# A state-space stage in which the rows of B and C come to every partition by broadcast transfers from memory, with the softplus work in two halves

## The chip, the cores and the metric

The kernel runs on one core of a Trainium2 chip. The metric is the device time of one execution in microseconds (us). The core has five engines that run their own instruction streams and meet at semaphores: TensorE (PE in the profile, PEld for its weight loads), VectorE (DVE), ScalarE (ACT), GpSimd (POOL) and SyncE (SP, which here issues transfers).

## The reference, cut to what matters

The whole program is a six-stage network on x of 8 x 64 tokens and 512 features: a cross attention (A), an RWKV block (B), two mixtures of experts (C, F), a second cross attention (D) and a selective state-space model (E). Every stage adds its result to x. The change lies in the fifth, E:

```python
def _forward(x, W_in, conv_w, conv_b, W_x, W_dt, b_dt, A_log, D, W_out):
    xv = x @ W_in                                   # 512 -> 1024 channels
    ...                                             # causal convolution over 4 taps
    xv = jax.nn.silu(xv)
    ssm = xv @ W_x                                  # 32 + 16 + 16 columns
    dt_raw = ssm[..., :DT_RANK]
    Bp = ssm[..., DT_RANK:DT_RANK + D_STATE]
    Cp = ssm[..., DT_RANK + D_STATE:]
    delta = jax.nn.softplus(dt_raw @ W_dt + b_dt)
    A = -jnp.exp(A_log)
    dA = jnp.exp(delta[..., None] * A)
    dBx = delta[..., None] * Bp[:, :, None, :] * xv[..., None]
    ...                                             # h[t] = dA[t] * h[t-1] + dBx[t]
    y = jnp.einsum('bldn,bln->bld', h, Cp)
    y = y + xv * D
    return y @ W_out
```

## The kernel before

The stages run one after the other, and each engine's program is written out by hand: every engine executes its own list in order, and a wait on a semaphore holds all that stands behind it on that engine.

In stage E the 1024 channels lie on the partitions in 8 blocks `c` of 128, and the 512 tokens (`N`) lie along the free axis. `e_ssm` holds `ssm` turned: 64 partitions (32 of dt, 16 of B, 16 of C) by 512 tokens, and ACT writes it from PSUM. The scan needs each row of B and C on all 128 partitions, since every channel multiplies by the same row. Before, PE makes these copies: a matmul with one column of the identity, broadcast to 128 columns, against `e_ssm` (line 1017 through the helper at 481), one per row, 24 rows in all: 8 rows of B (the others are folded into diagonals, below) and 16 of C. ACT copies each out of its bank (`rows_of`, line 1503, through the helper at 1107) to `e_B` and `e_C`.

These matmuls go through a ring of four PSUM banks, `ringS` (banks 4 to 7): PE waits until a bank is emptied, fills it, and ACT takes the fills in their order. The same ring carries, ahead of the rows, the 8 products `dt_raw @ W_dt` and, in the third group of rows, the transposes of the first scan input (`turned_inputs(0, ...)`, line 1010).

Delta is made in four pairs `p` of channel blocks, 1024 columns each. ACT adds the bias, takes the absolute value (line 1493, `dt_arg`) and exp of its negative (`small_exp`, line 1485, `dt_exp`); DVE's `cut` (lines 2423 and 2424) splits it at 1/64 (`dt_cut`); ACT's `logs` takes a square and Ln (lines 1500 and 1501, `dt_ln`); DVE's `softplus` puts delta together and multiplies it with xv (lines 2430 to 2434, `delta_made`). Identity, Abs and Copy need no table of their own; Sigmoid, Exp and Ln sit in different tables of ACT, and a change between them is an ACT_TABLE_LOAD.

The scan runs in 64 steps `j`: for each block c (j // 8), 8 steps `m` of two states each. A step is one TENSOR_TENSOR_SCAN of DVE over 1024 columns (line 2460). Its decay comes from ACT (`decays(j)`, line 1525). Its input comes in even steps from POOL (`drive(j)`, line 1656, which needs `delta_made` and the rows of B), in odd steps from PE (`inputs(j)`, line 1043: matmuls against diagonals that POOL makes at line 1641). The states are weighed with the rows of C by POOL (m in 1, 3, 4, 5, 7, line 1667) or DVE (m in 0, 2, 6, line 2469), and PE sums them in the bank `Y_BANK` (`y_sums`, line 1065). For odd j, `decays` waits for `delta_made` of 4. Three places tie the scan to PE's list: `all_emptied(ringS, ringV)` stands ahead of `inputs(1)`; `y_sums(j - 3)` stands behind `inputs(j)`; and `inputs(3)` waits for the scan of step 1 (`h_made`). Once per block PE also turns the next block's input, which ACT copies to `e_dxT` (line 1543), and multiplies the finished one by W_out (`project`, line 1028).

SP's queue has nothing to issue between the small weights of this stage (lines 2649 and 2650) and the first weights of stage F, which wait for `brows_free` at the end of stage E's scan.

Of the kernel before, what the change touches and what calls it, by code (L numbers as in the profile page):

```python
# [15 lines left out]
P = 128  # L16
# [98 lines left out]
def perceiver_kernel(nc, t, stages="ABCDEF"):  # L115

    with ExitStack() as ctx:
# [254 lines left out]

        e_row_at = {}

        def e_rows_in(which, j):

            return e_row_at[which, 2 * (j % STEPS) + 1]

# [70 lines left out]

        rows_summed = sem("rows_summed")  # L450
        pe_inputs, diag_made, dx_turned, dxT_made = sem("pe_inputs"), sem("diag_made"), sem("dx_turned"), sem("dxT_made")
        y_taken, picked, inputs_made = sem("y_taken"), sem("picked"), sem("inputs_made")
# [19 lines left out]
        def _(pe):  # L472
# [514 lines left out]
            def stage_e():  # L987
# [24 lines left out]

                for g in range(NS // G):
                    for which, first, n_rows in (("B", 0, 2), ("C", NS, 4)):
                        for n in range(G * g, G * g + n_rows):
                            group(ringS, lambda k: ps[:, k, :],
                                  [(ident[0:S, RANK + first + n:RANK + first + n + 1].broadcast_to([S, P]), e_ssm[0:S, :])])
                            e_row_at[which, n] = fillsS.n
                    if g == 2:
                        pe.wait_ge(delta_made, 1)  # L1020
                        ringS.fill(turned_inputs(0, ringS.claim(pe)))

                all_emptied(ringS, ringV)
# [70 lines left out]
        def _(act):  # L1094
# [368 lines left out]
            def stage_e():  # L1463
# [22 lines left out]

                for p in range(4):
                    for c in (2 * p, 2 * p + 1):
                        from_bank(e_de[:, c, :], whole, ACT.Identity, bias=col("b_dt")[:, c:c + 1])
                    if p:  # L1490
                        small_exp(p - 1)
                    act.wait_ge(ringS.emptied, takes.n)
                    nc.scalar.activation(e_pair(e_dA, p), e_pair(e_de, p), ACT.Abs).then_inc(dt_arg, 1)
                small_exp(3)
                act.wait_ge(neg_a, 2)
                nc.scalar.activation(e_ln_cut, e_cut, ACT.Ln, bias=1.0)
                def logs(p):
# [3 lines left out]
                    nc.scalar.activation(e_pair(e_dA, p), e_pair(e_dA, p), ACT.Ln, bias=1.0).then_inc(dt_ln, 1)  # L1501

                def rows_of(g):

                    for n in range(G * g, G * g + 2):
                        from_bank(e_B[:, N * (n // 4 * 2 + n % 2):N * (n // 4 * 2 + n % 2 + 1)], whole, ACT.Copy)
                    for n in range(G * g, G * (g + 1)):
                        from_bank(e_C[n // 8][:, N * (n % 8):N * (n % 8 + 1)], whole, ACT.Copy)

                def decays(j):  # L1510
# [15 lines left out]
                    ins.then_inc(da_made, 1)  # L1526

                logs(0)
                logs(1)
                rows_of(0)  # L1530
                logs(2)
                rows_of(1)
                logs(3)
                decays(0)
                rows_of(2)
                from_bank(e_dxT[:, 0, :], whole, ACT.Copy)
                rows_of(3)
                for j in range(1, 8 * STEPS):
# [50 lines left out]
        def _(pool):  # L1589
# [43 lines left out]
            def stage_e():  # L1633
# [11 lines left out]
                def drive(j):  # L1645

                    c = j // STEPS
                    if j < 4:
                        pool.wait_ge(delta_made, j + 1)
                    if j < STEPS:  # L1650
                        pool.wait_ge(ringS.emptied, e_rows_in("B", j))
                    if j >= 4:
                        pool.wait_ge(h_made, j - 3)
                        pool.wait_ge(hc_pool, e_weighed(j - 4)[0])
                    dx = e_dx[:, c:c + 1, :].broadcast_to([P, 2, N])
                    nc.gpsimd.tensor_tensor(e_h[:, 2 * (j % 4):2 * (j % 4) + 2, :], dx,
                                            e_rows_of("B", j).rearrange("p (n k) -> p n k", n=2),
                                            ALU.mult).then_inc(inputs_made, 1)

                def weigh_states(j):  # L1660

                    pool.wait_ge(h_made, j + 1)
                    if j < STEPS:
                        pool.wait_ge(ringS.emptied, e_rows_in("C", j))
                    if j >= 4:
# [86 lines left out]
        def _(dve):  # L1752
# [645 lines left out]
            def stage_e():  # L2398
# [36 lines left out]

                for p in range(4):
                    cut(p)
                for p in range(4):
                    softplus(p)

# [6 lines left out]
                for j in range(8 * STEPS):  # L2447
# [15 lines left out]
                    if not by_pool:  # L2463
                        dve.wait_ge(h_made, j + 1)
                        if j < STEPS:
                            dve.wait_ge(ringS.emptied, e_rows_in("C", j))
                        if j >= 4:
# [17 lines left out]
        def _(sp):  # L2485
# [159 lines left out]
            if "E" in stages:  # L2645
                sp.wait_ge(slot_free, 5)
                load(28, t["wE"], 4096)
                sp.wait_ge(ln_rows, NT * NORMS.index("E") + 1)
                sp.dma_start(e_wx, t["wx"].rearrange("p (c n) -> p c n", c=8)).then_inc(stage_w_in, 16)
                sp.dma_start(e_wdt[0:RANK], t["wdt"]).then_inc(stage_w_in, 16)  # L2650
            if "F" in stages:
                def up(q):
# [110 lines left out]
```

## Time and profile before

| | |
|---|---|
| time of three runs | 2331.04, 2333.87, 2336.32 us (median 2333.87) |
| the profiled execution's own time | 2334.33 us |
| its span in the trace | 2332.1 us |
| mean granted TensorE clock | 0.923 of full speed |
| PE, DVE, ACT, POOL busy | 88%, 53%, 41%, 26% |
| stage E | about 1799 us to 2116 us of the span |

Start times are counted from the start of the span. The 2.2 us between the span and the time lie outside the trace. A row of a timeline is one instruction or a run of like ones on one engine; "PEclk" is the clock that TensorE was granted, in parts of its full speed (1.00 is 2.4 GHz, 0.50 is 1.2 GHz). The busy shares are means over six stages with different limits, so the rows further on are of stage E alone.

### The profile page before, as it was taken

To read this page: it belongs to the slowest core of one execution; us is meant where nothing else is said; L and a number is where in the kernel's file an instruction comes from. 1 tells how busy PE (TensorE), PEld (TensorE's weight loads), DVE (VectorE), ACT (ScalarE), POOL (GpSimd) and SP (SyncE) were. 2 spreads that over 40 slices of the span, in tenths; PEclk is the share of its full clock that TensorE was granted. 3 is DMA by queue.
4 is the path that set the end of the run, shared out by engine and by line. 5 is a ranking of instruction groups with operands and counts; after the bars stand their busy time and mean duration, and the time that the engine had idled before them with its cause. 6 is when DMAs were issued, how large, how long until landed. Compare 5 with 4: busy or idle time off the path is not lost.

```text
span 2332.1 us, 31061 instructions
## 1 busy us (share of the span) xinstructions
PE 2045.5 (88%) x12588; PEld 1204.2 (52%) x12588; DVE 1239.9 (53%) x2319; ACT 963.4 (41%) x1559; POOL 612.9 (26%) x260
## 2 busy tenths in 40 slices
PE   6989898988989898749889789679998999993896
PEld 3555454555555555324467567434444346562774
DVE  4555464545464545996454424332332469994464
ACT  3444444444453533425136446411112554441573
POOL 3163535344352620000010100000000328882001
PEclk9999999999999999879889999879998859996898
DMA  7020202202020202211268578745961000005795
GB/s 284 1 85 1 85 23 63 59 27 72 15 86 1 61 1 95 86 72 38 111 249 337 209 275 357 289 149 189 338 230 70 6 0 1 1 1 220 261 365 195
DMA packets 77452, 292.11 MB, mean 125 GB/s; under 512 B 6528, under 2 KB 37504, under 8 KB 64304
## 3 DMA queue, kind: packets, MB, share of 16 engines
q1 hardware_dynamic: 64496, 262.35, 30.4%
q10 hardware_dynamic: 10256, 19.40, 2.3%
q0 software_dynamic: 2560, 8.39, 1.1%
q8 instruction: 100, 1.64, 0.3%
q14 instruction: 40, 0.33, 0.0%
HBM read 275.18 MB, written 18.87 MB: 126 GB/s over the span
## 4 chain that ended last, share of the span: by engine, by line
PE 70%; DVE 9%; ACT 7%; DMA 6%; POOL 4%; issue 3%; SPq 1%; ACTq 0%; POOLq 0%; DVEq 0%
PE ps L481 35%; PE ps L764 10%; PE ps L1065 5%; ACT arena L1177 3%; PE ps L1043 3%; PE ps L916 3%; DMA wbuf<-in_ctxT 2%; PE ps L571 2%; PE ps L559 2%; PE ps L879 2%; PE ps L723 2%; POOL arena L1606 2%; DVE arena L1826 1%; PE ps L587 1%; PE ps L1028 1%
## 5 line engine op out<-in xcount | busy, mean ns | idle before, releaser
L481 PE MATMUL ps<-arena,wbuf 128*128 128x400 f16 (+2 forms) x1792 | 394.2, 373 | 11.5 <-issue 6.7
L481 PE MATMUL ps<-wbuf,arena 128*128 128x512 f16 (+2 forms) x1400 | 348.4, 404 | 5.2 <-DVE arena L1826 4.5
L481 PEld LDWEIGHTS ps<-arena,wbuf 128*128 128x128 f16 (+1 forms) x1792 | 192.4, 111 | 193.1 <-issue 89.4
L1606 POOL TENSOR_TENSOR arena<-arena,cols 128x1601 f32<-128x1601 f32 x64 | 181.4, 2856 | 355.4 <-DVE small L1863 354.8
L1826 DVE SCALAR_TENSOR_TENSOR arena<-ps,arena 128x512 f16<-128x512 f32 (+2 forms) x236 | 140.2, 631 | 225.2 <-ACT arena L1130 225.2
L481 PEld LDWEIGHTS ps<-wbuf,arena 128*128 128x128 f16 (+2 forms) x1400 | 147.4, 109 | 182.8 <-issue 40.7
L1826 DVE SCALAR_TENSOR_TENSOR wbuf<-ps,wbuf 128x400 f16<-128x400 f32 (+3 forms) x256 | 138.0, 576 | 175.8 <-ACT wbuf L1130 175.1
L1130 ACT ACTIVATE wbuf<-ps 128x400 f16<-128x400 f32 (+3 forms) x256 | 121.2, 510 | 197.9 <-PE ps L481 195.2
L1107 ACT ACTIVATE arena<-ps 128x512 f32<-128x512 f32 x136 | 86.7, 638 | 274.3 <-PE ps L481 162.2
L1130 ACT ACTIVATE arena<-ps 128x512 f16<-128x512 f32 (+2 forms) x236 | 117.8, 549 | 182.7 <-PE ps L481 182.6
L481 PE MATMUL ps<-arena 128*128 128x512 f16 (+3 forms) x736 | 182.9, 406 | 8.5 <-DVE arena L1971 6.8
L764 PE MATMUL ps<-arena,wbuf 128*128 128x128 f32 x1408 | 166.2, 280 | 4.3 <-issue 4.3
L764 PEld LDWEIGHTS ps<-arena,wbuf 128*128 128x128 f32 x1408 | 165.5, 197 | 8.1 <-issue 5.5
L571 PE MATMUL ps<-cols,arena 128*128 128x128 f32 (+1 forms) x832 | 121.1, 302 | 52.6 <-ACT arena L1177 52.0
L2171 DVE SCALAR_TENSOR_TENSOR arena<-wbuf,arena 128x2048 f16<-128x2048 f32 x42 | 94.2, 2287 | 110.3 <-ACT arena L1383 110.3
L571 PEld LDWEIGHTS ps<-cols,arena 128*128 128x128 f32 (+1 forms) x832 | 106.3, 157 | 73.4 <-ACT arena L1177 61.6
L1698 POOL DMA_INDIRECT arena<-moe_out,arena x16 | 16.3, 1016 | 485.8 <-DMA moe_out<-arena 481.9
L1856 DVE CUSTOM_DVE_ANT_0 arena<-ps,arena 128x400 f32<-128x400 f32 (+1 forms) x256 | 134.0, 568 | 11.5 <-PE ps L559 11.5
L481 PEld LDWEIGHTS ps<-arena 128*128 128x128 f16 (+3 forms) x736 | 76.8, 107 | 106.7 <-issue 19.2
L1065 PE MATMUL ps<-arena,cols 128*128 128x512 f32 x256 | 118.6, 602 | 0.7 <-ACT arena L1543 0.7
L1177 ACT ACTIVATE arena<-arena,small 128x1601 f32<-128x1601 f32 x64 | 103.9, 1624 | 30.3 <-DVE small L1863 30.3
L1693 POOL DMA_INDIRECT moe_in<-hn,arena x12 | 15.7, 1309 | 313.5 <-DVE arena L2137 310.4
(303 smaller groups left out, 3279.7 us busy)
## 6 DMA issues: line engine op xcount, KB each, us to landing
wbuf<-in_wC SPq DMA_DIRECT2D x20, 2052.0 KB, 7.6
wbuf<-in_wC SPq DMA_DIRECT2D x20, 2048.0 KB, 12.1
wbuf<-in_wF SPq DMA_DIRECT2D x15, 2048.0 KB, 8.8
wbuf<-in_ctx SPq DMA_DIRECT2D x48, 512.0 KB, 7.6
arena<-in_ctxT SPq DMA_DIRECT2D x24, 800.0 KB, 6.6
wbuf<-in_wF SPq DMA_DIRECT2D x15, 1024.0 KB, 9.9
wbuf<-in_wB SPq DMA_DIRECT2D x12, 1024.0 KB, 8.9
wbuf<-in_ctxT SPq DMA_DIRECT2D x14, 800.0 KB, 8.3
```

Of the source, the lines that this page charges most:

```text
L481: mm = nc.tensor.matmul(out(bank), a, b, start=(k == 0), stop=(k == len(pairs) - 1))
L571: mm = nc.tensor.transpose(ps[0:n, bank, P * j:P * (j + 1)], a_S[:, p % 2, P * kt:P * kt + n], ident)
L764: mm = nc.tensor.matmul(ps[:, bank, P * f:P * (f + 1)], w[:, P * o:P * (o + 1)], rows_of, start=(n == 0), stop=(n == len(pairs) - 1))
L916: mm = nc.tensor.matmul(ps[S * h:S * (h + 1), bank, :], d_PT[0:n, kt, S * h:S * (h + 1)], d_ctx[0:n, kt, h, :], start=(kt == 0), stop=(kt ...
L1065: mm = nc.tensor.matmul(ps[:, Y_BANK, :], ident, e_hC[:, 2 * (j % 4) + n, :], start=(m == 0 and n == 0), stop=(m == STEPS - 1 and n == 1))
L1107: ringS.empty(nc.scalar.activation(out, part(bank), func, **kw))
L1130: nc.scalar.activation(out, part(bank), ACT.Copy, scale=scale).then_inc(hi_made, 1)
L1177: nc.scalar.activation(a_S[:, p % 2, :], a_S[:, p % 2, :], ACT.Exp, bias=a_nm[:, p:p + 1], accum_out=a_rs[:, p:p + 1]).then_inc(probs_made, 1)
L1606: nc.gpsimd.tensor_tensor(a_bias[:, p % 2, :], a_dist, col("slopes")[:, p:p + 1].broadcast_to([P, S2]), ALU.mult).then_inc(bias_made[p % 2 ...
L1826: V.scalar_tensor_tensor(out=lo, in0=part(bank), scalar=scale, in1=hi, op0=ALU.mult, op1=ALU.subtract).then_inc(ring.emptied, 1)
L1856: ringV.empty(V.tensor_tensor_reduce(a_S[:, r, lo:hi], ps[:, bank, 0:hi - lo], a_bias[:, r, lo:hi], 1.0, -3e38, ALU.add, ALU.max, a_mx[:, ...
L2171: V.scalar_tensor_tensor(out=flat(halves[1])[:, cut], in0=w[:, cut], scalar=W_UP, in1=flat(halves[0])[:, cut], op0=ALU.mult, op1=ALU.subtr ...
```

## The change

The 24 matmuls that copy rows, ACT's 24 copies of them, and the waits on `ringS` that stood for them are gone. In their place SP writes the 32 rows of B and C from `e_ssm` to an internal tensor `ssm_rows` in memory (64 KB), waits for that, and reads it back with eight transfers that broadcast: for each group `g` two rows of B (512 KB over 128 partitions) and four rows of C (1024 KB), 6144 KB in all. DVE and POOL wait for `scan_rows_in[g]` in the first eight steps.

ACT's and DVE's lists are regrouped: the arguments of pairs 0 and 1, their logs, then the arguments of pairs 2 and 3 and their logs; on DVE cut 0 and 1, softplus 0 and 1, then the same for 2 and 3. The copy of the first turned input stands behind the last `logs`, and `decays(0)` behind it.

```diff
+        ssm_rows = nc.dram_tensor("ssm_rows", (2 * NS, N), F32, kind="Internal").ap()
...
-                for g in range(NS // G):
-                    for which, first, n_rows in (("B", 0, 2), ("C", NS, 4)):
-                        for n in range(G * g, G * g + n_rows):
-                            group(ringS, lambda k: ps[:, k, :],
-                                  [(ident[0:S, RANK + first + n:RANK + first + n + 1].broadcast_to([S, P]), e_ssm[0:S, :])])
-                            e_row_at[which, n] = fillsS.n
-                    if g == 2:
-                        pe.wait_ge(delta_made, 1)
-                        ringS.fill(turned_inputs(0, ringS.claim(pe)))
-
+                pe.wait_ge(delta_made, 1)
+                ringS.fill(turned_inputs(0, ringS.claim(pe)))
                 all_emptied(ringS, ringV)
...
-                for p in range(4):
+                def arguments(p):
+
                     for c in (2 * p, 2 * p + 1):
                         from_bank(e_de[:, c, :], whole, ACT.Identity, bias=col("b_dt")[:, c:c + 1])
-                    if p:
+                    if p % 2:
                         small_exp(p - 1)
                     act.wait_ge(ringS.emptied, takes.n)
                     nc.scalar.activation(e_pair(e_dA, p), e_pair(e_de, p), ACT.Abs).then_inc(dt_arg, 1)
-                small_exp(3)
-                act.wait_ge(neg_a, 2)
-                nc.scalar.activation(e_ln_cut, e_cut, ACT.Ln, bias=1.0)
+                    if p % 2:
+                        small_exp(p)
+
...
-                def rows_of(g):
-
-                    for n in range(G * g, G * g + 2):
-                        from_bank(e_B[:, N * (n // 4 * 2 + n % 2):N * (n // 4 * 2 + n % 2 + 1)], whole, ACT.Copy)
-                    for n in range(G * g, G * (g + 1)):
-                        from_bank(e_C[n // 8][:, N * (n % 8):N * (n % 8 + 1)], whole, ACT.Copy)
...
+                arguments(0)
+                arguments(1)
+                act.wait_ge(neg_a, 2)
+                nc.scalar.activation(e_ln_cut, e_cut, ACT.Ln, bias=1.0)
                 logs(0)
                 logs(1)
-                rows_of(0)
+                arguments(2)
+                arguments(3)
                 logs(2)
-                rows_of(1)
                 logs(3)
+                from_bank(e_dxT[:, 0, :], whole, ACT.Copy)
                 decays(0)
-                rows_of(2)
-                from_bank(e_dxT[:, 0, :], whole, ACT.Copy)
-                rows_of(3)
...
-                        pool.wait_ge(ringS.emptied, e_rows_in("B", j))
+                        pool.wait_ge(scan_rows_in[j // 2], 32)
...
-                for p in range(4):
-                    cut(p)
-                for p in range(4):
-                    softplus(p)
+                for first in (0, 2):
+                    for p in (first, first + 1):
+                        cut(p)
+                    for p in (first, first + 1):
+                        softplus(p)
...
+                sp.wait_ge(ringS.emptied, marks["BT"] - 1)
+                sp.dma_start(ssm_rows, e_ssm[RANK:RANK + 2 * NS, :]).then_inc(ssm_out, 16)
+                sp.wait_ge(ssm_out, 16)
+                for g in range(NS // G):
+                    for dst, first, n_rows in ((e_rows_of("B", 2 * g), G * g, 2),
+                                               (e_C[g // 2][:, N * (G * g % 8):N * (G * g % 8 + G)], NS + G * g, G)):
+                        sp.dma_start(dst.rearrange("p (n k) -> p n k", n=n_rows),
+                                     ssm_rows[first:first + n_rows].partition_broadcast(P)).then_inc(scan_rows_in[g], 16)
```

The instruction lists show what this moves. First PE, from the dt products to `inputs(3)`. Line 481 is the helper that issues every such matmul, 1010 the first turned input, 1043 `inputs`. Before:

```order
L481 MATMUL ps<-arena 128x512 [waits scalar_bank_emptied] x8
L481 MATMUL ps<-arena,cols 128x512 [waits scalar_bank_emptied] x18
L1010 MATMUL ps<-cols,arena 128x128 [waits scalar_bank_emptied,delta_made]
L1010 MATMUL ps<-cols,arena 128x128 x3
L481 MATMUL ps<-arena,cols 128x512 [waits scalar_bank_emptied] x6
L1043 MATMUL ps<-wbuf,arena 128x128 [waits diag_made,vector_bank_emptied,scalar_bank_emptied]
L1043 MATMUL ps<-wbuf,arena 128x128 x7
L1043 MATMUL ps<-wbuf,arena 128x128 [waits h_made,diag_made]
```

And now (lines are those of the changed kernel):

```order
L478 MATMUL ps<-arena 128x512 [waits scalar_bank_emptied] x8
L1007 MATMUL ps<-cols,arena 128x128 [waits scalar_bank_emptied,delta_made]
L1007 MATMUL ps<-cols,arena 128x128 x3
L1032 MATMUL ps<-wbuf,arena 128x128 [waits diag_made,vector_bank_emptied,scalar_bank_emptied]
L1032 MATMUL ps<-wbuf,arena 128x128 x7
L1032 MATMUL ps<-wbuf,arena 128x128 [waits h_made,diag_made]
```

The 18 and 6 row copies between the dt products and `inputs(1)` are gone; only the wait for `delta_made` and the emptied rings is left there.

Second ACT, from the second pair's absolute value to the first decays. Line 1096 is its copy out of a bank, 1483 Abs, 1474 `small_exp`, 1514 the small Ln of the threshold, 1490 and 1491 `logs`, 1508 `decays`. Now:

```order
L1474 ACTIVATE arena<-arena 128x1024 [waits dt_arg]
L1514 ACT_TABLE_LOAD
...
L1483 ACTIVATE arena<-arena 128x1024 [waits scalar_bank_emptied]
L1096 ACTIVATE arena<-ps,cols 128x512 [waits scalar_bank_filled] x2
L1474 ACT_TABLE_LOAD
...
L1490 ACTIVATE arena<-arena,small 128x1024 [waits dt_cut]
L1491 ACT_TABLE_LOAD
L1491 ACTIVATE arena<-arena 128x1024
...
L1096 ACTIVATE arena<-ps 128x512 [waits scalar_bank_filled]
L1508 ACT_TABLE_LOAD
```

From the first `small_exp` to the first decays there were three table loads (ahead of lines 1485, 1496 and 1525); there are five now, since Exp and Ln alternate twice.

Third DVE, behind the first two cuts (lines 2408 and 2409; before 2423 and 2424). Now:

```order
L2409 TENSOR_SCALAR arena<-arena 128x1024
L2415 SCALAR_TENSOR_TENSOR arena<-arena 128x1024 [waits dt_ln]
L2416 SCALAR_TENSOR_TENSOR arena<-arena,small 128x1024 [waits dve_done]
...
L2419 MEMSET arena 128x16 [waits dve_done]
L2408 TENSOR_SCALAR arena<-arena 128x1024 [waits dt_exp]
L2409 TENSOR_SCALAR arena<-arena 128x1024
L2408 TENSOR_SCALAR arena<-arena 128x1024 [waits dt_exp]
L2409 TENSOR_SCALAR arena<-arena 128x1024
L2415 SCALAR_TENSOR_TENSOR arena<-arena 128x1024 [waits dt_ln]
```

The cuts of pairs 2 and 3 stood ahead of the first softplus; they stand behind the second one now.

## Rows read from the trace of the kernel before

**Rows 1.** The page: its span, and the engines of the chain that ended last.
```profile
span 2332.1 us, 31061 instructions
PE 70%; DVE 9%; ACT 7%; DMA 6%; POOL 4%; issue 3%; SPq 1%; ACTq 0%; POOLq 0%; DVEq 0%
```

**Rows 2.** The chain in order of time, 1867 to 1914 us: start, length, what.
```profile
1867.61 24.26 PE ps L481 x28
...
1892.92 10.55 PE ps L481 x12
...
1904.14 3.80 PE ps L1043 x16
...
1910.46 2.77 PE ps L1043 x16
```

**Rows 3.** Timeline of DVE, 1856 to 1911 us: start, length, instruction [idle before].
```profile
1856.55 0.69 DVE L2423 TENSOR_SCALAR arena<-arena 128x1024 f32<-128x1024 f32 x1 [0.75 <-ACT arena L1485]
...
1865.13 1.23 DVE L2430 SCALAR_TENSOR_TENSOR arena<-arena 128x1024 f32<-128x1024 f32 x1 [2.20 <-ACT arena L1501]
...
1870.25 1.20 DVE L2430 SCALAR_TENSOR_TENSOR arena<-arena 128x1024 f32<-128x1024 f32 x1
...
1871.49 3.25 DVE L2431 SCALAR_TENSOR_TENSOR arena<-arena,small 128x1024 f32<-128x1024 f32 x1
...
1877.32 1.20 DVE L2430 SCALAR_TENSOR_TENSOR arena<-arena 128x1024 f32<-128x1024 f32 x1
...
1884.28 1.73 DVE L2430 SCALAR_TENSOR_TENSOR arena<-arena 128x1024 f32<-128x1024 f32 x1 [1.77 <-ACT arena L1501]
...
1889.96 2.30 DVE L2460 TENSOR_TENSOR_SCAN ps<-ps,arena 128x1024 f32<-128x1024 f32 x1
1892.30 1.22 DVE L2469 TENSOR_TENSOR arena<-ps,hn 128x1024 f32<-128x1024 f32 x1
1908.03 2.29 DVE L2460 TENSOR_TENSOR_SCAN arena<-arena,ps 128x1024 f32<-128x1024 f32 x1 [14.51 <-PE ps L1043]
```

**Rows 4.** Timeline of ACT, 1845 to 1887 us.
```profile
1845.12 0.59 ACT L1107 ACTIVATE arena<-ps 64x512 f32<-64x512 f32 x1 [3.19 <-PE ps L481]
...
1851.12 1.28 ACT L1485 ACT_TABLE_LOAD   x1
...
1853.38 1.04 ACT L1493 ACTIVATE arena<-arena 128x1024 f32<-128x1024 f32 x1
...
1860.54 1.06 ACT L1485 ACTIVATE arena<-arena 128x1024 f32<-128x1024 f32 x1
...
1866.04 1.04 ACT L1501 ACTIVATE arena<-arena 128x1024 f32<-128x1024 f32 x1
...
1885.56 1.30 ACT L1525 ACTIVATE ps<-arena,small 128x512 f32<-128x512 f32 x2
```

**Rows 5.** Timeline of POOL, its drives of steps 0, 2 and 6.
```profile
1870.42 3.24 POOL L1656 TENSOR_TENSOR arena<-arena,wbuf 128x1024 f32<-128x1024 f32 x1 [15.77 <-DVE arena L2434]
1882.59 2.34 POOL L1656 TENSOR_TENSOR arena<-arena,wbuf 128x1024 f32<-128x1024 f32 x1 [8.93 <-DVE arena L2434]
...
1918.34 2.35 POOL L1656 TENSOR_TENSOR arena<-arena,wbuf 128x1024 f32<-128x1024 f32 x1
```

**Rows 6.** Stretches: length, busy us of PE, PEld, DVE, ACT, POOL, then PEclk.
```profile
1867.00:1904.00 37.00, 35.84 (x44) 13.67 (x44) 24.05 (x21) 20.60 (x34) 5.58 (x2) 0.50 0.00 0
...
1912.00:1916.00 4.00, 3.31 (x12) 2.40 (x12) 3.97 (x4) 1.87 (x4) 3.06 (x2) 0.50 0.00 0
1916.00:1920.00 4.00, 4.00 (x7) 1.57 (x7) 2.23 (x1) 2.90 (x5) 3.96 (x2) 0.70 0.00 0
1980.00:2020.00 40.00, 40.00 (x176) 24.04 (x175) 36.85 (x21) 19.11 (x30) 33.44 (x16) 1.00 0.00 0
```

**Rows 7.** DMA issues by line: KB of one, median us from issue to landing.
```profile
arena<-in_kpos SPq DMA_DIRECT2D x8, 800.5 KB, 4.7
...
moe_in<-in_ctx SPq DMA_DIRECT2D x1, 3202.0 KB, 32.7
```

More of the change, by code:

```diff
@@ L371, in e_weighed @@
             return by_pool, j + 1 - by_pool
-        e_row_at = {}
-        def e_rows_in(which, j):
-            return e_row_at[which, 2 * (j % STEPS) + 1]
+        ssm_rows = nc.dram_tensor("ssm_rows", (2 * NS, N), F32, kind="Internal").ap()
         def e_by_pe(j):
@@ L450, in perceiver_kernel @@
         rows_summed = sem("rows_summed")
+        ssm_out, scan_rows_in = sem("ssm_out"), [sem("scan_rows%d_in" % g) for g in range(4)]
         pe_inputs, diag_made, dx_turned, dxT_made = sem("pe_inputs"), sem("diag_made"), sem("dx_turned"), sem("dxT_made")
@@ L1663, in weigh_states @@
                     if j < STEPS:
-                        pool.wait_ge(ringS.emptied, e_rows_in("C", j))
+                        pool.wait_ge(scan_rows_in[j // 2], 32)
                     if j >= 4:
@@ L2465, in stage_e @@
                         if j < STEPS:
-                            dve.wait_ge(ringS.emptied, e_rows_in("C", j))
+                            dve.wait_ge(scan_rows_in[j // 2], 32)
                         if j >= 4:
```

## Prediction, made before the result was known

> **What bounds the kernel now.** I read the page first: the chain that ended last is 70% PE [rows 1]. That is a mean over six stages, so I went on to the chain in order of time within stage E. There it shows two blocks of row copies on PE, 24.26 us for 28 of their matmul instructions and 10.55 us for another 12, and then 3.80 us of `inputs(1)` [rows 2]. The timeline of DVE shows what this holds up. Delta is complete when the scan of step 0 starts at 1889.96; the scan of step 1 starts at 1908.03, with 14.51 us of idle time ahead of it that PE's line 1043 ended [rows 3]. So the front of the stage has two runners: the delta work of ACT and DVE, ready at about 1890, and PE's row copies, ready at 1903.5. The second one sets the time of the scan.
>
> Behind that the loop is PE's. From 1980 to 2020 PE is busy for all of 40.00 us and DVE for 36.85 [rows 6]; PE takes up `inputs(3)` at 1910.46 [rows 2], when the scan of step 1 has ended, and is hardly idle until the stage ends. Whatever time that scan is moved by, PE's whole loop moves by it, and stage F behind it too, since F's first weights wait for the loop's end. The question is thus when step 1 can be scanned once the row copies are gone.
>
> **What the change removes.** The 48 row instructions of PE (24 rows, two each) and ACT's 24 copies. `inputs(1)` then waits for the diagonals and for ACT's last copy out of a bank. That limit is replaced by the delta chain, which now runs in two halves. I lay it out from the rows.
>
> First half. ACT is unchanged to the second Abs, which starts at 1853.38 and takes 1.04 [rows 4]. The second `small_exp` can follow at 1854.45. Before, the last `small_exp` started at 1860.54 and the first softplus followed at 1865.13 [rows 3, 4], so everything between (the Exp, a table load, the small Ln, a Square, a Ln) keeps its length and is 6.09 us earlier: first softplus at 1859.0. ACT's second Ln ended at 1867.08 (1866.04 + 1.04) and now ends at 1861.0. DVE's cuts are ready in time: two of 0.69 each per pair [rows 3], the second pair done by about 1857.1.
>
> A softplus by itself takes 5.12 us (1865.13 to 1870.25); the next took 7.07 (1870.25 to 1877.32), because its second instruction took 3.25 where the others take about 1.25, while POOL's first drive ran from 1870.42 [rows 3, 5]. The same pair of events comes again: softplus 0 ends at 1864.2, `delta_made` starts the drive of step 0, and softplus 1 ends at 1864.2 + 7.07 = 1871.2.
>
> Second half. ACT from 1861.0: four bank copies of 0.59, two Abs and two Exp of 1.04 and 1.06, and a table load of 1.28 [rows 4], together 7.8 us, done at about 1868.8; this lies beside DVE's softplus 1, which ends 2.4 us later. DVE then cuts: 1.3 us for pair 2 (1872.5), 1.3 more for pair 3. ACT's Square (1.04), a table load (1.28) and a Ln (1.0) give 1876.0, and only here does a new load stand on the path. Softplus 2: 5.12, to 1881.2. It releases the drive of step 2, so softplus 3 takes between 5.12 and 7.07. Before, that drive came at 1882.59 and met only the first 0.65 us of softplus 3 (1.73 instead of 1.20), which took 5.65 in all (1884.28 to the scan at 1889.96, less the last MEMSET) [rows 3, 5]. Now it comes 0.1 us behind the start of softplus 3, as the drive of step 0 did with softplus 1, so I take the upper end, 7.07: delta is complete at 1888.3.
>
> The Trainium skill (SBUF — State Buffer, section "SBUF: two separate sides") says that VectorE and GpSimd take the port pair that they share as a lock, whoever starts first, for a whole instruction. By that rule too softplus 3 would lose about the length of a drive once; without it the sum would be 1.95 us shorter.
>
> The scan of step 0 starts at once, as before. ACT's copy of the turned input and `decays(0)` wait for the Ln of pair 3 (about 1878), then cost 0.6 + 1.28 + 1.3 and are done by 1881.3. PE's `inputs(1)` is free at 1878.7 and takes 3.8 [rows 2], done by about 1883. Both are hidden behind softplus 2 and 3, with more than 5 us to spare; with that cover gone each would cost its own length. Scan 0 takes 2.3 and DVE's weighing 1.2 [rows 3], less a small overlap: the scan of step 1 can start at 1888.3 + 3.5 = 1891.8. `decays(1)`, which waits for all four deltas, takes 1.3 [rows 4] and is ready at 1889.7. `decays(2)` waits for step 0's weighing and is ready at 1893.3, against a scan of step 2 at 1894.0. So step 1 moves from 1908.03 to 1891.8, **16.2 us earlier**.
>
> **What the change adds.** The nine transfers. Rows of the same kind in this trace: the key positions, 800.5 KB broadcast over the partitions, land in 4.7 us, 170 KB/us with the latency counted in [rows 7]. `e_ssm` is written at 1845.7 [rows 4]; I give the write of 64 KB those same 4.7 us, so reading starts at 1850.4. At 170 KB/us the four groups of 1536 KB land at about 1859, 1868, 1877 and 1887. They are wanted by the drives of steps 0, 2, 4 and 6. Step 0's is at 1864, step 2's at 1881, and step 6's, which was at 1918.34 [rows 5], at 1902. All are hidden. The slow bound is the copy from memory to memory, 3202 KB in 32.7 us, 98 KB/us [rows 7]: groups at 1866, 1881, 1897 and 1913. The last is then 11 us late for step 6. I take the first value since it is the same kind of access. SP has nothing of its own to issue until the loop ends, so its queue costs nothing.
>
> **TensorE's clock.** The row copies ran at 0.50 of full speed [rows 6], so they give back no warm engine: PE went into the loop slow before as well, the stretch 1912 to 1916 is at 0.50 and 1916 to 1920 at 0.70 [rows 6]. Now PE is idle from about 1883 to 1894. The slow part of the loop was 4 us and, by the 0.70, 60% of the next 4: 6.4 us, of which half is lost. If it is as long now, the difference is nothing; if it is shorter or longer by 3 us, 1.5 us either way. I take nothing.
>
> **Sum.** 2334.33 - 16.2 = 2318.1 us against the profiled execution's own time. That execution is 0.46 above the median of the three runs, so for a median I say **2318.0**.
>
> **Rivals.**
> - *The loads of tables cost more than their rows.* The Trainium skill (ScalarE: Activation LUTs, "What ACT_TABLE_LOAD costs") gives 1.28 us for the load and 1.38 for a drain with it, for every switch; two switches more speak against this change. The trace shows a load of 1.28 at 1851.12, and the Abs that stands one Exp behind it starts at 1853.38 [rows 4]: 0.98 us are left for the Exp of 1.06, and no room for a drain. Worked out from this kernel's rows: if a load should cost up to twice its row, one of the two new ones delays the Ln of pair 2 by at most 1.28, as the Exp load has 2.4 us of cover. Gain 14.9, time 2319.3. Chance 0.05.
> - *PE stays slow in the loop.* The loop fills PE at 1.00 [rows 6], so each us at 0.50 loses half. With 20 us slow instead of 6.4: 6.8 lost, gain 9.4, time 2324.8. For it: PE is idle for 11 us ahead of `inputs(3)`, before for 2.5. Against: it had already fallen before. Chance 0.09.
> - *The rows land late, but not too late.* At the slow bound step 6 waits 11 us: gain 5, time 2329, at the edge of what can be told from no change. Against it stands the broadcast row. Chance 0.04.
> - *Slower than before: the broadcasts become the bound.* One mechanism: the last group arrives behind the place where step 6's drive stood before, 1918. That is so below 6144 KB / (1918.3 - 1850.4) = 90 KB/us, if 128 readers of the same bytes should block each other. At two thirds of the slow bound, 65 KB/us, the last group lands at 1945: 27 us slower, 2361. Chance 0.03.
> - *The change doesn't move step 1*, because something else that the 14.5 us of waiting hid stands there. I found nothing: only `all_emptied`, the diagonals, which POOL makes while ACT still takes the dt products, and `delta_made`. Chance 0.02, no change.
>
> **How the numbers follow.** The forecast has 0.77. Its own bounds: 1.95 less if softplus 3 isn't held, 1.5 for the clock either way, 1.4 for the loads, and the runs shown differ by 2.5 about their median: 2313 to 2323. The range goes on to 2325.5, to take in most of the slow clock. About 0.2%, or 4.7 us, is what a measurement of this kernel can tell from no change. The forecast, the loads and the slow clock lie far on the faster side, the late rows on its edge (0.03 to it, 0.01 to the same): faster 0.94, same 0.03 with the last rival, slower 0.03.
>
> **What the profile after would show.** Right: no line 481 between the dt products and `inputs(1)`; softplus 0 at about 1859, softplus 2 at 1876, the last MEMSET of the deltas at about 1888; one instruction of about 3.2 us in softplus 1 and one in softplus 3; scan 1 at about 1892, 3.5 us behind the deltas, with no wait for PE; nobody waiting for `ssm_rows`; PE busy throughout the loop. Wrong: a DMA as releaser of POOL or DVE in the first eight steps; a gap ahead of scan 1 that ACT or PE ends; PEclk at 0.50 beyond 1905; more than the load's 1.28 us between ACT's Square and Ln of pair 2.

## The result and the profile after

| | before | after |
|---|---|---|
| median of four runs | 2335.03 us (2331.04 to 2336.32) | 2312.35 us (2307.82 to 2314.22) |
| the profiled execution's own time | 2334.33 us | 2314.22 us |
| its span | 2332.1 us | 2312.4 us |
| mean granted TensorE clock | 0.923 | 0.926 |

The ratio is 0.9903, with a 95% interval of 0.9884 to 0.9922: 22.7 us faster, 18 to 27 by the interval. The forecast was 2318.0, and its range, 2313 to 2325.5, ended 0.65 us above the measured median. One of the 17 runs of the kernel before that stand beside the first repeat further on took 8791 us, a slow one; ratios and means leave it out, and only the median of 2334.11 counts it.

The page after, its span and the engines of the chain (to [rows 1]):

```profile
span 2312.4 us, 30952 instructions
PE 70%; DVE 10%; ACT 7%; DMA 5%; POOL 4%; issue 3%; SPq 1%; ACTq 0%; POOLq 0%; DVEq 0%
```

The chain in order of time (to [rows 2]; lines are those of the changed kernel, 1032 is `inputs`, 1054 `y_sums`, 2446 the scan):

```profile
1881.67 3.25 DVE arena L2416
...
1887.59 2.27 DVE ps L2446
...
1891.02 2.29 DVE arena L2446
...
1893.44 3.75 PE ps L1032 x16
...
1898.34 3.70 PE ps L1054 x8
```

The row copies are gone from it. Up to the scan of step 1 it now runs through DVE's softplus instructions, and only then into PE.

DVE's timeline (to [rows 3]; 2408 is a cut, 2415 and 2416 the first two instructions of a softplus):

```profile
1858.28 1.23 DVE L2415 SCALAR_TENSOR_TENSOR arena<-arena 128x1024 f32<-128x1024 f32 x1 [2.04 <-ACT arena L1491]
...
1863.40 1.20 DVE L2415 SCALAR_TENSOR_TENSOR arena<-arena 128x1024 f32<-128x1024 f32 x1
...
1864.64 3.25 DVE L2416 SCALAR_TENSOR_TENSOR arena<-arena,small 128x1024 f32<-128x1024 f32 x1
...
1870.47 0.67 DVE L2408 TENSOR_SCALAR arena<-arena 128x1024 f32<-128x1024 f32 x1
...
1875.31 1.23 DVE L2415 SCALAR_TENSOR_TENSOR arena<-arena 128x1024 f32<-128x1024 f32 x1 [2.37 <-ACT arena L1491]
...
1880.44 1.20 DVE L2415 SCALAR_TENSOR_TENSOR arena<-arena 128x1024 f32<-128x1024 f32 x1
...
1881.67 3.24 DVE L2416 SCALAR_TENSOR_TENSOR arena<-arena,small 128x1024 f32<-128x1024 f32 x1
...
1887.55 2.30 DVE L2446 TENSOR_TENSOR_SCAN ps<-ps,arena 128x1024 f32<-128x1024 f32 x1
1889.88 1.22 DVE L2455 TENSOR_TENSOR arena<-ps,hn 128x1024 f32<-128x1024 f32 x1
1891.02 2.27 DVE L2446 TENSOR_TENSOR_SCAN arena<-arena,ps 128x1024 f32<-128x1024 f32 x1
```

Stage E begins 0.76 us earlier here than in the trace before, so 0.76 has to be added before these times are held against the forecast's: softplus 0 at 1859.0 (forecast 1859.0), softplus 2 at 1876.1 (1876.0), the deltas complete at 1888.3 (1888.3), scan 1 at 1891.8 (1891.8). The second instruction of softplus 1 and of softplus 3 takes 3.2 us, each beside one of POOL's drives. POOL (to [rows 5]):

```profile
1863.58 3.23 POOL L1641 TENSOR_TENSOR arena<-arena,wbuf 128x1024 f32<-128x1024 f32 x1 [9.69 <-DVE arena L2419]
1880.61 3.23 POOL L1641 TENSOR_TENSOR arena<-arena,wbuf 128x1024 f32<-128x1024 f32 x1 [13.80 <-DVE arena L2419]
```

ACT (to [rows 4]; 1474 is `small_exp`, 1490 and 1491 `logs`, 1508 `decays`):

```profile
1844.37 0.59 ACT L1096 ACTIVATE arena<-ps 64x512 f32<-64x512 f32 x1 [3.19 <-PE ps L478]
...
1866.97 1.06 ACT L1474 ACTIVATE arena<-arena 128x1024 f32<-128x1024 f32 x1
1871.78 1.15 ACT L1490 ACTIVATE arena<-arena,small 128x1024 f32<-128x1024 f32 x1 [3.75 <-DVE arena L2409]
1872.93 1.28 ACT L1491 ACT_TABLE_LOAD   x1
1874.22 1.06 ACT L1491 ACTIVATE arena<-arena 128x1024 f32<-128x1024 f32 x1
```

The load between Square and Ln takes 1.28 us and the Ln starts 0.01 behind it. The drain of 1.38 us that the Trainium skill (ScalarE: Activation LUTs, "What ACT_TABLE_LOAD costs") adds to each switch is not to be seen here; the measurement decides. A load costs its row, and the rival in which it costs twice as much falls.

Stretches (to [rows 6]; length, busy us of PE, PEld, DVE, ACT, POOL, then PEclk, DMA share, GB/s):

```profile
1882.00:1893.00 11.00, 0.00 (x0) 0.00 (x0) 10.82 (x7) 3.13 (x5) 1.83 (x1) 0.50 0.00 0
1893.00:1897.00 4.00, 3.56 (x17) 3.59 (x18) 3.71 (x3) 0.76 (x2) 3.62 (x2) 0.50 0.00 0
1897.00:1901.00 4.00, 3.31 (x11) 1.67 (x11) 3.70 (x2) 3.04 (x5) 2.37 (x2) 0.98 0.00 0
1960.00:2000.00 40.00, 40.00 (x182) 24.53 (x182) 36.78 (x21) 17.68 (x28) 33.43 (x15) 1.00 0.00 1
```

PE rests 11.9 us ahead of `inputs(3)` (1881.58 to 1893.44), works 3.7 us at 1.2 GHz and is then at full speed for the rest of the loop. Before, it rested 2.5 us, and the clock did something else: it was at full speed when `inputs(3)` began, then fell for 6.8 us. The stretches around it and the first eight `y_sums` in the kernel before:

```profile
1908.20:1911.20 3.00, 0.74 (x6) 0.77 (x7) 3.00 (x2) 0.00 (x0) 0.81 (x1) 1.00 0.00 0
1911.60:1918.40 6.80, 6.11 (x17) 3.65 (x17) 6.60 (x4) 3.17 (x6) 5.82 (x4) 0.50 0.00 0
```

```profile
1914.78 5.47 PE L1065 MATMUL ps<-arena,cols 128*128 128x512 f32 x8 [0.69 <-ACT arena L1543]
```

So `inputs(3)` takes 3.75 us now and took 2.77, and the first eight `y_sums` instructions take 3.70 and took 5.47. The part from scan 1 to the end of the stage is 206.1 us against 207.3.

The transfers (to [rows 7]; KB of one, median us from issue to landing):

```profile
wbuf<-ssm_rows SPq DMA_DIRECT2D x4, 512.0 KB, 8.4
hn<-ssm_rows SPq DMA_DIRECT2D x2, 1024.0 KB, 7.9
wbuf<-ssm_rows SPq DMA_DIRECT2D x2, 1024.0 KB, 13.3
ssm_rows<-arena SPq DMA_DIRECT2D x1, 64.0 KB, 1.6
```

The write takes 1.6 us, the slowest read 14.5 from an issue at 1850.6 or earlier, so all rows are there by about 1865, and no engine ever waits for them.

To see where a difference in time lies I measure stages: from the start of ACT's square root in one stage's norm to that of the next, A from the start of the span and F to its end. Over all traces of this study, in us:

| trace | A | B, C | D | E | F |
|---|---|---|---|---|---|
| before | 932.6 | 594.4 | 277.9 | 310.3 | 216.8 |
| after | 931.5 | 594.8 | 277.9 | 292.9 | 215.3 |
| changed again | 933.1 | 594.7 | 274.6 | 292.8 | 215.3 |
| changed, third | 932.3 | 594.3 | 274.7 | 292.9 | 215.3 |
| rows only | 928.7 | 594.9 | 275.0 | 299.1 | 215.3 |
| halves only | 931.9 | 594.5 | 277.9 | 313.4 | 215.0 |
| drives moved | 930.8 | 594.7 | 274.6 | 289.1 | 215.0 |
| drives moved, again | 930.8 | 594.2 | 274.7 | 289.2 | 214.9 |
| warm matmuls (10) | 930.6 | 595.0 | 275.0 | 295.4 | 214.9 |
| warm matmuls (12) | 932.6 | 594.6 | 274.8 | 291.9 | 218.1 |
| rows late | 929.2 | 594.5 | 277.9 | 292.5 | 218.2 |
| drives, warm (7) | 932.1 | 594.8 | 277.8 | 288.9 | 218.5 |
| drives, warm (11) | 930.2 | 594.7 | 274.6 | 287.9 | 216.2 |
| before, again | 930.6 | 594.5 | 278.0 | 310.3 | 216.9 |
| before, four looks | 930.1, 934.3, 930.8, 930.6 | 594.5, 595.3, 594.3, 594.6 | 274.6, 274.6, 277.9, 274.7 | 308.7, 308.8, 310.3, 310.3 | 218.5, 218.2, 217.0, 217.0 |

In the profiled pair stage E is 17.5 us shorter, F 1.5 and A 1.1, and B with C is 0.4 longer: 19.7 us in all. The times of these two executions differ by 20.1; the rest of the 22.7 is where they lie among the four runs of each kernel. The experiments ask two things: are the terms within stage E what I said, and is the rest real.

### The profile page after: what moved, and what is told of

Read it like the earlier page. It is cut to its first block, busy times and chain, and to the rows that moved or that the text cites. A ratio compares the mean times of both kernels' runs of the same rounds, so it can differ in the third digit from the quotient of the medians.

```text
span 2312.4 us, 30952 instructions
## 1 busy us (share of the span) xinstructions
PE 2004.3 (87%) x12540; PEld 1188.9 (51%) x12540; DVE 1241.5 (54%) x2319; ACT 953.6 (41%) x1537; POOL 613.6 (27%) x260
## 4 chain that ended last, share of the span: by engine, by line
PE 70%; DVE 10%; ACT 7%; DMA 5%; POOL 4%; issue 3%; SPq 1%; ACTq 0%; POOLq 0%; DVEq 0%
PE ps L478 35%; PE ps L761 10%; PE ps L1054 5%; ACT arena L1166 3%; PE ps L913 3%; PE ps L1032 3%; PE ps L568 2%; DMA wbuf<-in_ctxT 2%; PE ps L556 2%; PE ps L876 2%; PE ps L720 2%; POOL arena L1591 2%; DVE arena L1811 1%; PE ps L584 1%; PE ps L1017 1%
## 5 line engine op out<-in xcount | busy, mean ns | idle before, releaser
L478 PEld LDWEIGHTS ps<-arena 128*128 128x128 f16 (+3 forms) x736 | 76.9, 107 | 106.8 <-issue 19.2
```

The source lines that it names most:

```text
L478: mm = nc.tensor.matmul(out(bank), a, b, start=(k == 0), stop=(k == len(pairs) - 1))
```

## The experiments

**The changed kernel again**, each time beside further runs of the kernel before. No edit.

> The changed kernel once more, for the size of the gain. Theory 1 (the delta chain sets the scan, the rest is TensorE's clock rising at a luckier moment in the loop and in stage F): scan of step 1 again at about 1891 us, 17 us earlier than before, and a median gain of 17 to 20 us. Rival (a steady extra of 5 us or more that the forecast overlooked): a gain of 22 us or more again, with a place in the trace that is earlier every time.

> The changed kernel a third time, beside its variants on one chip. Theory 1 (stage E is 17.5 us shorter, the rest of a median gain is scatter of TensorE's clock in stages whose code is the same): stage E at 292.8 us, median gain 17 to 21 us. Rival (a steady extra outside stage E): 22 us or more, with stage D at 274.6 and stage F at 215.3.

Measured: 2311.31 against 2334.11, ratio 0.9917 (0.9901 to 0.9934), and 2311.89 against 2330.04, ratio 0.9926 (0.9912 to 0.9939). By the ratios the gains are 19.4 us (15.4 to 23.1) and 17.2 (14.2 to 20.5). The medians as they stand differ by 22.8 and 18.2, so in the first repeat the rival's 22 us is met by one reading and not by the other. Over all the runs on record the means are 2332.1 (63 runs of the kernel before) and 2312.5 (15 of the changed one), 19.7 us apart. Stage E is 292.8 and 292.9 us, stage D 274.6 and 274.7, and stage F 215.3 both times. The second rival had named these lengths of D and F too; its gain of 22 us didn't come.

**Is the rest a steady effect outside stage E?** The kernel before, once with timing and four times for a trace alone.

> The kernel before once more, for its scatter and a second trace. Theory 1 (what the gain has beyond the delta chain and the loop comes from moments at which TensorE's clock rises, also in stages whose code is the same): the length of stage D, 277.9 us in the first trace, can come out at 274.6 here too, and stage E at 310 to 311 us. Rival (the change shortens stages D and F in some steady way): stage D at 277.9 and stage F at 216.8 again.

> One more trace of the kernel before. Theory 1 (stage D takes 274.7 or 277.9 us by chance, whatever the kernel): among four such traces at least one or two with stage D at about 274.7 us. Rival (the kernel before is at 277.9 every time, so the changed kernel gains 3.2 us in a stage whose code it doesn't touch): all four at 277.9.

> The second of four traces of the kernel before, with the same expectations: stage D at 274.7 in some of them by theory 1, at 277.9 in all by the rival.

> The third of four traces of the kernel before, with the same expectations: stage D at 274.7 in some of them by theory 1, at 277.9 in all by the rival.

> The fourth of four traces of the kernel before, with the same expectations: stage D at 274.7 in some of them by theory 1, at 277.9 in all by the rival.

Measured: 2332.53 against 2332.04 of the same kernel beside it (ratio 1.0007, 0.9997 to 1.0017), and 2328.16, 2333.00, 2332.13 and 2329.45 for the looks. The trace with timing has stage D at 278.0 and F at 216.9, the very lengths of the rival. The looks tell more. With the two traces there were already, stage D takes about 277.9 us in three of the six and 274.6 in three. So the kernel before has the short stage D too. What tells the two lengths apart is TensorE's clock. The start of stage D, the first look with the short one, then the trace with timing and the long one:

```profile
1524.60:1533.00 8.40, 6.39 (x23) 4.58 (x24) 5.07 (x11) 0.30 (x1) 0.00 (x0) 0.67 0.71 246
```

```profile
1525.00:1533.40 8.40, 6.31 (x19) 4.45 (x20) 5.13 (x12) 0.30 (x1) 0.00 (x0) 0.50 0.70 244
```

The same instructions of the same kernel, and in the same 8.4 us the clock rose in one run (0.67 on the mean) and not in the other (0.50). A second such place, 42 us into the stage (0.91 against 0.50 over 4 us), makes up the rest of the 3.3. The fourth look rises late too and makes it up at later places. For stage D the rival falls. Whether the short one comes as often with either kernel was not settled (three in six before, eight in twelve of the kernels with some part of the change).

For stage F it doesn't fall. F takes 216.8 to 218.5 us in the six traces of the kernel before and 215.3 in all three of the changed one. Where it is 218.2 or 218.5, stage E is 1.6 shorter, so that E and F together take 527.0 to 527.3 us in all six, and 508.1 to 508.2 in all three: 18.8 to 19.2 us less, whichever traces are held against each other. From scan 1 to the end of the span it is 424.0 to 424.3 us against 421.3 to 421.4, 2.8 less on the mean. In the profiled pair 1.2 of this is in the loop and 1.5 in stage F, 59 us into it, in the same work on the kernel before and then on the changed one:

```profile
2174.00:2178.00 4.00, 4.00 (x46) 4.00 (x44) 3.92 (x2) 2.51 (x4) 0.00 (x0) 0.57 0.01 4
```

```profile
2156.00:2160.00 4.00, 4.00 (x75) 4.00 (x73) 4.00 (x2) 2.70 (x3) 0.00 (x0) 1.00 0.02 4
```

Before, the clock falls there for 3.4 us, half of which is lost. So some 2.8 us behind scan 1 come back in every trace of these two kernels: in the loop, where only waits of the first eight steps differ, and in stage F, which no edit touches. Why the clock falls at that place with one kernel and not with the other stays open; the variants below have stage F anywhere from 214.9 to 218.5 us.

**Rows only.** Broadcast transfers, everything else in the order of before:

```diff
-                arguments(0)
-                arguments(1)
+                for p in range(4):
+                    arguments(p)
+                small_exp(3)
...
-                for first in (0, 2):
-                    for p in (first, first + 1):
-                        cut(p)
-                    for p in (first, first + 1):
-                        softplus(p)
+                for p in range(4):
+                    cut(p)
+                for p in range(4):
+                    softplus(p)
```

> Broadcast transfers, but the arguments, cuts, logs and softplus in the order of before. Theory 1: softplus 0 starts at 1865 instead of 1858, softplus 1 and 3 are each held 2 us by a drive, delta is complete at about 1889, 1.2 us later than in the changed kernel; time 1 to 1.5 us above it. Rival (the halves carry a large part of the gain, by keeping ACT and DVE both at work): 4 us or more above it.

DVE's timeline, and PE's first sums in the loop:

```profile
1861.31 1.23 DVE L2409 SCALAR_TENSOR_TENSOR arena<-arena 128x1024 f32<-128x1024 f32 x1 [2.20 <-ACT arena L1488]
...
1889.19 2.28 DVE L2439 TENSOR_TENSOR_SCAN arena<-arena,ps 128x1024 f32<-128x1024 f32 x1
```

```profile
1896.90 5.77 PE L1054 MATMUL ps<-arena,cols 128*128 128x512 f32 x8 [0.69 <-ACT arena L1522]
```

I hold scan 1 against POOL's diagonals, which start at one place of every kernel's stage E: 1846.57 in the trace before, 1845.81 after, 1842.76 here. Scan 1 comes 61.5, 45.2 and 46.4 us behind them. So the transfers alone gain 15.0 us at the scan, the halves 1.2 more, as expected. The median of 2315.40 (ratio 0.9934, 0.9920 to 0.9948) is 4.1 us above the changed kernel, which is what the rival had said. In the trace another 2.4 us went in the loop, where the eight sums above took 5.77 us instead of 3.70, and 2.6 ahead of the diagonals. Both are PE at its lower clock. The 2.6 are not of this order: the trace with ten warm matmuls, whose code ahead of the diagonals is the changed kernel's, has them too. Whether the 2.4 in the loop come back, one trace can't tell; this stays open.

**Halves only.** The kernel before with the two halves, row copies still by PE and ACT:

```diff
+                arguments(0)
+                arguments(1)
...
                 logs(0)
                 logs(1)
+                arguments(2)
+                arguments(3)
                 rows_of(0)
                 logs(2)
```

> Halves, but the row copies still by PE and ACT. Theory 1: PE's copies set the scan of step 1 as before; ACT takes the first row only behind the arguments of pair 3, about 1.5 us later than before, so scan 1 at about 1909.5, time 1 to 2 us above the kernel before. Rival (the halves help by themselves): 2 us or more below it.

```profile
1909.11 2.29 DVE L2467 TENSOR_TENSOR_SCAN arena<-arena,ps 128x1024 f32<-128x1024 f32 x1 [15.02 <-PE ps L1043]
```

Scan 1 waits 15.0 us for PE, as before, and comes 63.2 us behind the diagonals, 1.7 later. The time is 2333.20, ratio 1.0001 (0.9993 to 1.0010): no gain. The loss of 1.7 us at the scan doesn't stand out of the medians; in the trace stage E is 3.1 us longer and stage F 1.8 shorter. The halves are worth something only once the row copies are gone.

**Drives moved.** POOL's drives of steps 0 and 2 out of the way of DVE's softplus:

```diff
-                    if j < 4:
-                        pool.wait_ge(delta_made, j + 1)
+                    if j == 0:
+                        pool.wait_ge(delta_made, 1)
+                        pool.wait_ge(dt_cut, 4)
+                    elif j < 4:
+                        pool.wait_ge(delta_made, 4)
```

> The changed kernel, with POOL's drive of step 0 held back until the fourth cut is done (where DVE idles 2.4 us) and that of step 2 until all deltas are there. Theory 1 (DVE waits for a whole drive, 2.0 us in softplus 1 and 2.0 us in softplus 3): both second instructions of softplus 1 and 3 back to about 1.3 us, delta complete 3.5 to 4 us earlier, time 3.5 to 4 us below the changed kernel. Rival (another engine is just behind DVE, ACT's logs or PE): under 2 us.

> The kernel with POOL's drives of steps 0 and 2 moved, again. Theory 1: stage E at 289.1 us, 3.7 us less than the changed kernel beside it; median 3 to 5 us below it. Rival (the first difference was luck): medians within 1.5 us of each other.

DVE and POOL in the first of the two:

```profile
1860.51 1.28 DVE L2419 SCALAR_TENSOR_TENSOR arena<-arena,small 128x1024 f32<-128x1024 f32 x1
...
1875.58 1.28 DVE L2419 SCALAR_TENSOR_TENSOR arena<-arena,small 128x1024 f32<-128x1024 f32 x1
```

```profile
1866.98 2.35 POOL L1644 TENSOR_TENSOR arena<-arena,wbuf 128x1024 f32<-128x1024 f32 x1 [17.23 <-DVE arena L2412]
1879.61 2.35 POOL L1644 TENSOR_TENSOR arena<-arena,wbuf 128x1024 f32<-128x1024 f32 x1 [10.28 <-DVE arena L2422]
```

Both instructions are back at 1.28 us and both drives at 2.35; scan 1 comes 41.3 us behind the diagonals, 3.9 earlier; stage E takes 289.1 and 289.2 us, and E with F 504.1 both times, 4.0 less than in the changed kernel. The medians are 2307.31 and 2307.89 (ratios 0.9903 and 0.9905), each 4.0 us below the changed kernel beside it. This version beats both kernels. It also shows that the waits in softplus 1 and 3 were the price of two drives, 2.0 us each, and that nothing stands right behind DVE on the path.

**Rows late.** The write to memory waits for the first delta:

```diff
                 sp.wait_ge(ringS.emptied, marks["BT"] - 1)
+                sp.wait_ge(delta_made, 1)
```

> The changed kernel with the write of B and C held back until the first delta is made, 18 us later. Theory 1 (the transfers are hidden with 10 us and more to spare): the first group lands at about 1869, the drive of step 0 then starts there and holds one of DVE's cuts instead of softplus 1; last group by 1884; scan of step 1 at the same place within 0.5 us, time the same within 1 us. Rival (the transfers are close to the path): 3 us or more above the changed kernel.

POOL's first drive, and the softplus instruction that it held:

```profile
1869.77 2.34 POOL L1641 TENSOR_TENSOR arena<-arena,wbuf 128x1024 f32<-128x1024 f32 x1 [18.49 <-DMA hn<-ssm_rows]
```

```profile
1870.74 2.45 DVE L2415 SCALAR_TENSOR_TENSOR arena<-arena 128x1024 f32<-128x1024 f32 x1 [2.38 <-ACT arena L1491]
```

Now POOL does wait for a transfer, and the scan loses nothing by it: it comes 44.5 us behind the diagonals, 0.7 earlier than in the changed kernel, since part of the drive falls into a gap of DVE's. The time is 2312.77, ratio 0.9927 (0.9911 to 0.9944). The transfers can come 18 us later at no cost to the scan. Stage F is 218.2 us in this trace, 2.9 longer, but the median doesn't show that as a loss. The drive held softplus 2 and not a cut, which is where the expectation was off.

**Warm matmuls.** PE's idle time between `inputs(1)` and `inputs(3)` filled with products that nobody reads (10, then 12; with the moved drives 7, then 11):

```diff
+                    if j == 1:
+                        for k in range(10):
+                            nc.tensor.matmul(ps[:, 7, :], ident, e_xv[:, k % 8, :], start=True, stop=True)
```

> The changed kernel with ten matmuls of 128 x 512 behind inputs(1), whose result nobody reads, so that TensorE works through its idle time ahead of inputs(3). Theory 1 (the loop's first us are slow because TensorE comes out of an idle stretch): inputs(3) takes 1.95 us instead of 3.75, the clock is at 1.00 from the start of the loop, the wait ahead of the scan of step 5 goes from 2.1 us to nearly nothing, time 1.5 to 2 us below the changed kernel. Rival (TensorE's clock is not what the loop's start waits for): no change.

> The changed kernel with twelve idle-time matmuls instead of ten, so that TensorE works until 0.4 us ahead of inputs(3) and doesn't rest for 2.2 us. Theory 1 (the clock fell in the earlier run because of that rest): inputs(3) at 1.95 instead of 3.35 and 3.75 us, scan 1 to the end of stage E 204 to 205 us instead of 206.0, so 1 to 2 us less than the changed kernel. Rival (the clock falls at that place whatever TensorE did): inputs(3) at 3.3 us or more, no gain.

> Both at once, with seven matmuls: POOL's drives of steps 0 and 2 out of DVE's way, and TensorE kept at work ahead of inputs(3). Theory 1: the two gains add, 5.5 to 6 us below the changed kernel, stage E about 287.5 us long. Rival (the second is covered by the first): 4 us.

> Moved drives and eleven idle-time matmuls that end just ahead of inputs(3). Theory 1: stage E at 287 to 288 us, 5 to 6 us below the changed kernel. Rival (idle-time matmuls gain nothing): as the kernel with moved drives alone, 289 us.

PE with ten of them, and the stretches around `inputs(3)`:

```profile
1880.36 9.88 PE L1065 MATMUL ps<-arena,cols 128*128 128x512 f32 x20
1892.44 3.35 PE L1032 MATMUL ps<-wbuf,arena 128*128 128x128 f32 x16 [2.20 <-DVE arena L2449]
```

```profile
1891.00:1892.00 1.00, 0.00 (x0) 0.00 (x0) 1.00 (x1) 1.00 (x2) 0.00 (x0) 1.00 0.00 0
...
1893.00:1894.00 1.00, 1.00 (x7) 1.00 (x6) 1.00 (x1) 0.00 (x0) 1.00 (x1) 0.50 0.00 0
```

and with twelve:

```profile
1879.17 11.52 PE L1065 MATMUL ps<-arena,cols 128*128 128x512 f32 x24
1891.25 2.02 PE L1032 MATMUL ps<-wbuf,arena 128*128 128x128 f32 x16 [0.56 <-DVE arena L2449]
```

With ten, PE came up to full speed, rested 2.2 us and fell back just as `inputs(3)` began: 3.35 us, and from scan 1 to the stage's end 205.9 us, no better than 206.1. The expectation of 1.95 us missed. (Its stage E is 295.4 us for the 2.6 us ahead of the diagonals.) With twelve the rest is 0.6 us and `inputs(3)` takes 2.02; scan 1 to the end is 205.0 us, 1.1 less; with the moved drives and eleven it is 205.0 against 206.3. So the slow start of the loop is worth 1 to 1.3 us within stage E and comes from PE's rest. It is no gain in the whole: stage F takes 218.1 us with twelve against 215.3, and 216.2 with the drives and eleven against 214.9, so from scan 1 to the end of the span it is 423.2 us against 421.3, and 421.2 against 421.2. The medians agree: 2312.93 with twelve, 2311.89 without beside it; 2309.24 with the drives and eleven, 2307.89 without; 2314.62 and 2312.85 for the other two. Ratios are 0.9926, 0.9909, 0.9935 and 0.9920. The gains expected of the medians (1.5 to 2, 1 to 2, 5.5 to 6 and 5 to 6 us below the changed kernel) all missed. The lengths expected within stage E came out with twelve (204 to 205 us from scan 1) and with the drives and eleven (287 to 288), and not with the other two.

## Why the prediction was wrong, point by point

- *What bounds the front.* Right. With the row copies gone the delta chain sets scan 1, and no other wait took their place. Rows only and halves only split it: the first does 15.0 of the 16.2 us, the second nothing by itself.
- *The delta chain.* Right in each term that was measured: 5.12 for a free softplus, 7.07 for both that a drive holds, one new load of 1.28 on the path. Forecast 16.2 us at scan 1; measured 16.25 against the diagonals in the first trace, and between 16.24 and 16.26 whichever of the six traces before and the three after are compared.
- *Softplus 3 takes the upper end.* Right, and moving the drives showed the cause.
- *The transfers are hidden.* Right, with more to spare than I gave: 1.6 us for the write instead of 4.7, and the last group by 1865 instead of 1887.
- *TensorE's clock: "I take nothing".* This is the step that failed: a term set at nothing, with 1.5 us allowed for it in the loop and none behind it. Behind scan 1 the changed kernel is 2.8 us shorter on the mean, and between 2.6 and 3.0 whichever traces are compared; in the profiled pair 1.2 of it is in the loop and 1.5 in stage F. The gain that comes back is 19.0 us, of which 16.2 is the forecast's own term. The reading behind the nothing was off as well: PE did not go into the loop slow before. Its clock was at 1.00 from 1908.2 to 1911.2 and fell after that.
- *"The runs shown differ by 2.5 about their median".* Too small, from three runs. Stage D by itself takes 274.6 or 277.9 us, A with the start of the span 928.7 to 934.3, and the kernel before has run between 2326.8 and 2336.9 us. The 19.0 us alone would put the changed kernel at 2316.0 against the first median of 2335.03, inside the range; the other 3.7 are scatter, and that part of the 22.7 is luck. The later medians, 2311.31 and 2311.89, lie below the range too, beside a kernel before that has 2332.1 on the mean.
- *The sum.* 2318.1 less 0.46 is 2317.7 and not 2318.0, and the bounds of 1.95, 1.5 and 2.5 reach down from 2318.0 to 2312.05 and not to 2313. Added up as they stand they would have taken in the first median, with the wrong terms.
- *The rivals.* None came true. The slow part of the loop became shorter and not longer; no row came late; the loads cost their row. "It had already fallen before", said against the slow clock, is not what the trace before shows.

## What to carry to other kernels

A wait on the chain hides a second runner. Lay that one out instruction by instruction from the trace, and the time that it sets can be known to a few tenths; the copies were worth 16 us, not the 35 that they kept PE busy. Rows broadcast by transfers cost this kernel nothing, with an empty queue and the first reader 18 us behind the write. A range, though, has to take in the scatter of the whole program. Compare stage lengths over several traces, and their sums: a length that jumps by itself in one stage can be given back in the next, and a steady difference can stand where nobody edited.

## What the runs showed of the hardware

- An operation of DVE with two operands in SBUF and one of POOL don't overlap here: the one takes its 1.2 us and the other then 2.35, during which DVE's next instruction stands still (3.25 instead of 1.28). Two drives moved by some us gave back 3.9.
- TensorE's clock fell to 1.2 GHz behind a rest of 2.2 us and stayed at 2.4 GHz over one of 0.6. After the 11.9 us of rest in the changed kernel it was back at 2.4 GHz when `inputs(3)` ended. In the kernel before it had stayed at 1.2 GHz through 36 us of row copies with PE busy [rows 6], was at 2.4 GHz from 1908.2 to 1911.2, while PE worked 0.74 us, and then at 1.2 GHz again for 6.8 us.
- The same instructions of the same kernel meet that clock at different moments from run to run: stage D took 274.6 or 277.9 us. In the kernel before, stages E and F moved by 1.6 us against each other while their sum stayed within 0.3.
- 128 readers of the same 4 or 8 KB of memory don't hold each other up in a way that shows: 6144 KB landed in about 18 us, at 398 to 413 GB/s from 1852 to 1864.
